# Halves instead of whole chunks in the spectral tower, grouped spectral steps, fp32r row products and no dummy products

### Which function is being tuned?

```python
x = coords @ fc0_w + fc0_b                      # 3 -> 32 channels
x = jnp.transpose(x, (0, 3, 1, 2))
for sw, cw, cb in ((sw0, cw0, cb0), (sw1, cw1, cb1), (sw2, cw2, cb2), (sw3, cw3, cb3)):
    x1 = _spectral_conv(x, sw)                  # rfft2, keep 20x20 modes, mix channels by sw, irfft2
    x2 = jnp.einsum('bchw,oc->bohw', x, cw) + cb[None, :, None, None]
    x = _gelu(x1 + x2)
x = jnp.transpose(x, (0, 2, 3, 1))
x = _gelu(x @ fc1_w + fc1_b)
return (x @ fc2_w + fc2_b)[..., 0]
```

### What was edited?

- A quarter's chunks are now of half the images (8) and four rows, 16 chunks: first eight chunks of one half, then eight of the other. There are still 32 units per layer.
- The spectral stage runs in groups: all `spec` products of one half, those of the other half (256 columns each, where they had 512), then all ten mixes, then all `cols` of the first half, then of the second. VS holds one half (20 ky), so the second half's copies wait until the first half's have left. ACT and DVE share these copies.
- `spec` of the first half waits only for the first half of T.
- `rows` is three fp32r products of high and low parts. ACT writes the high part from PSUM and DVE the low one, where one DVE copy stood.
- UT has four slots, not two. T<-U goes as two DMAs of half the size on two queues; stores of V go in five batches per half on two queues.
- All dummy products are gone. The next layer's first two splits are made within the pixel stage, and its first `conv` stands among the last rows.
- Some buffers lie elsewhere or share their place.

```diff
-        for i in range(PAIRS + 2):
-            if i < PAIRS:
-                yield layer, "lift" if layer == 0 else "spec", i, 0
-            if 1 <= i <= PAIRS:
-                yield layer, "mix", i - 1, 0
-            if i >= 2:
-                yield layer, "cols", i - 2, 0
...
-        yield layer, "warm", 1, WARM_BEFORE_TABLES
...
+        else:
+            for i in range(PAIRS):
+                yield layer, "spec", 0, i
+            yield layer, "conv", 1, 0
+            for i in range(PAIRS):
+                yield layer, "spec", 1, i
+        for i in range(PAIRS):
+            yield layer, "mix", i, 0
...
+        for half in range(2):
+            for i in range(PAIRS):
+                yield layer, "cols", half, i
+        for n in range(UNITS):
...
+            yield layer, "rows", CHUNKS - 2, 0
+            yield layer, "pix", UNITS - 1, 0
+            yield layer, "rows", CHUNKS - 2, 1
+            yield layer + 1, "conv", 0, 0
+            for rows in range(2):
+                yield layer, "rows", CHUNKS - 1, rows
...
-                    if a == 0:
-
-                        for r in range(4):
-                            pe.wait_ge(u_out[r], (q * FORWARD + layer) * (16 * UNITS))
+                    if b == 0:
+
+                        for landed in t_first + t_second:
+                            pe.wait_ge(landed, (q * FORWARD + layer - 1) * (16 * UNITS // U_SLOTS) + (a + 1) * (8 * UNITS // U_SLOTS))
...
-                        mm = pe.matmul(bank[64 * kyh:64 * kyh + 64, :], spec_t[:, :], T[:, 2 * a + kyh, :], start=True, stop=True)
+                        mm = pe.matmul(bank[64 * kyh:64 * kyh + 64, 0:256], spec_t[:, :], T[:, 2 * b + kyh, 256 * a:256 * a + 256],
+                                       start=True, stop=True)
...
-                        pe.matmul(h_banks[kyh][:, :], cols_t[rows, :], GT[rows, a % 2, :], start=True, stop=True).then_inc(h_filled, 1)
-                elif kind == "warm":
-
-                    for n in range(b):
-                        pe.matmul(p_banks[a][:, :], conv_r[:, 0, 0:128], conv_r[:, 0, :], start=True, stop=True)
+                        pe.matmul(cols_banks[b % 2][kyh][:, 0:256], cols_t[rows, :],
+                                  SG[rows, b, 256 * a:256 * a + 256], start=True, stop=True).then_inc(cols_filled, 1)
...
-                    pe.matmul(r_banks[ROWS_AT[stage] % 2][0:80, :], rows_c[:, 0:80], XT[:, a % 2, b, :], start=True, stop=True) \
-                      .then_inc(rows_filled, 1)
+                    for k, (data, table) in enumerate(PRODUCTS):
+                        mm = pe.matmul(r_banks[ROWS_AT[stage] % 2][0:80, :], rows_r[:, table, :], XT_halves[data][:, a % 2, 2 * b:2 * b + 2, :],
+                                       start=(k == 0), stop=(k == 2))
+                    mm.then_inc(rows_filled, 1)
...
+                    if a == 1:
+
+                        for left in (vs_out[ky // 4], first_even[ky // 4]):
+                            act.wait_ge(left, (q * LAYERS + layer) * 32 + (16 if left is vs_out[ky // 4] else 32))
+                    act.activation(VS[:, ky, :], cols_banks[b % 2][0][:, 0:256], ACT.Copy).then_inc(v_even, 1)
...
+                elif kind == "pix":
+                    act.wait_ge(p_filled, q * P_USES + P_AT[stage] + 1)
+                    act.activation(XT_halves[0][:, a // 2 % 2, :, 128 * (a % 2):128 * (a % 2) + 128],
+                                   p_banks[P_AT[stage] % 2][:, :].rearrange("p (r n) -> p r n", r=4), ACT.Copy).then_inc(pix_high, 1)
...
-                    copy = dve.tensor_copy(XT[:, a % 2, :, 128 * b:128 * b + 128], bank[:, :].rearrange("p (r n) -> p r n", r=4))
+                    dve.wait_ge(pix_high, (q * FORWARD + layer) * UNITS + a + 1)
+                    high, low = (x[:, a // 2 % 2, :, 128 * (a % 2):128 * (a % 2) + 128] for x in XT_halves)
+                    copy = dve.tensor_tensor(low, bank[:, :].rearrange("p (r n) -> p r n", r=4), high, ALU.subtract)
```

More of the change, by code:

```diff
@@ L24 @@
 PIX = HEIGHT * WIDTH
-UNITS = 8
+EIGHTHS = 8
+CHUNKS = 2 * EIGHTHS
+UNITS = 2 * CHUNKS
 KYQ = MODES // 4
@@ L58, in tower_stages @@
-        yield layer, "split", 0, 1
-        yield layer, "conv", 0, 1
-        yield layer, "warm", 1, WARM_BEFORE_TABLES
[L61 to L65, removed]
+        if layer == 0:
+            for i in range(PAIRS):
+                yield layer, "lift", i, 0
+        else:
[4 more added lines that the diff above has]
+                yield layer, "spec", 1, i
@@ new lines, in tower_stages @@
+        for i in range(PAIRS):
+            yield layer, "mix", i, 0
+        if layer == 0:
+            for n in range(2):
+                yield layer, "split", n, 0
+                yield layer, "conv", n, 0
+        for half in range(2):
+            for i in range(PAIRS):
+                yield layer, "cols", half, i
+        for n in range(UNITS):
+            if n + 2 < UNITS:
+                yield layer, "split", n + 2, 0
+            elif not last:
+                yield layer + 1, "split", n + 2 - UNITS, 0
+            yield layer, "z", n, 0
@@ L66, in tower_stages @@
             if last:
-                if g == 1 and u >= 1:
-                    yield layer, "fc2", u - 1, 0
+                if n % 4 == 1 and n >= 4:
+                    yield layer, "fc2", n // 4 - 1, 0
                 if n >= 1:
-                    yield layer, "fc1", (n - 1) // GROUPS, (n - 1) % GROUPS
+                    yield layer, "fc1", n - 1, 0
             else:
-                if n >= 5:
-                    yield layer, "rows", (n - 5) // GROUPS, (n - 5) % GROUPS
+                if n >= 4:
+                    yield layer, "rows", (n - 4) // 2, n % 2
@@ L74, in tower_stages @@
                 if n >= 1:
-                    yield layer, "pix", (n - 1) // GROUPS, (n - 1) % GROUPS
-            if n + 2 < UNITS * GROUPS:
-                yield layer, "conv", (n + 2) // GROUPS, (n + 2) % GROUPS
+                    yield layer, "pix", n - 1, 0
+            if n + 2 < UNITS:
+                yield layer, "conv", n + 2, 0
         if last:
-            yield layer, "fc1", UNITS - 1, GROUPS - 1
-            yield layer, "fc2", UNITS - 1, 0
-        else:
-            yield layer, "pix", UNITS - 1, GROUPS - 1
-            yield layer, "rows", UNITS - 2, 3
-            for r in range(4):
-                yield layer, "rows", UNITS - 1, r
+            yield layer, "fc1", UNITS - 1, 0
@@ L88, in uses, with chunk, unit @@
+            yield layer, "fc2", UNITS // 4 - 1, 0
+        else:
+            yield layer, "rows", CHUNKS - 2, 0
[4 more added lines that the diff above has]
+                yield layer, "rows", CHUNKS - 1, rows
+def chunk(c):
+    return c // EIGHTHS, c % EIGHTHS
+def unit(n):
+    half, u = chunk(n // 2)
+    return 2 * half + n % 2, u
 def uses(*kinds, each=1):
@@ L102 @@
 Z_AT, Z_USES = uses("z")
-H_AT, H_USES = uses("cols", "fc1", each=2)
+H_AT, H_USES = uses("fc1", each=2)
+COLS_AT, COLS_USES = uses("cols")
 FORWARD = LAYERS - 1
-V_SLOTS = 5
+BATCHES = 5
+UT_SLOTS = 4
+U_SLOTS = 4
 PRODUCTS = ((0, 0), (0, 1), (1, 0))
@@ L161, in sem @@
         return ctx.enter_context(nc.semaphore(name))
+    with ExitStack() as under:
+        XP = under.enter_context(nc.sbuf_tensor("XP", [128, GROUPS, J, 128], F32))
     T = sb("T", [128, MODES, 512])
[L166 to L169, removed]
+    VS = sb("VS", [128, MODES, 256])
+    U = sb("U", [128, U_SLOTS, 512])
     W = sb("W", [128, PAIRS, KXM * CH])
-    XP = sb("XP", [128, GROUPS, J, 128])
     rows_c, spec_c = sb("rows_c", [128, WIDE]), sb("spec_c", [128, 2, 2, WIDE])
@@ L177, in tower @@
     conv0_w = room.enter_context(nc.sbuf_tensor("conv0_w", [128, 2, 128], F32R))
-    UT = sb("UT", [80, 2, 4, 512])
+    rows_r = room.enter_context(nc.sbuf_tensor("rows_r", [128, 2, 80], F32R))
+    with ExitStack() as under:
+        XT_halves = [under.enter_context(nc.sbuf_tensor(name, [128, 2, 4, 256], F32R)) for name in ("XT_high", "XT_low")]
+    SG = sb("SG", [128, PAIRS, 512])
+    UT = sb("UT", [128, UT_SLOTS, 4, 256])
     Y = sb("Y", [128, 2, 512])
     X = sb("X", [128, GROUPS, 32, 2 * WIDTH])
-    XT = sb("XT", [128, 2, 4, 512])
     XS = room.enter_context(nc.sbuf_tensor("XS", [128, 2, 2, 512], F32R))
@@ L208, in tower @@
     rows_filled, rows_emptied = sem("rows_filled"), sem("rows_emptied")
[L209 to L214, removed]
+    small_begun, high_made, x_split = sem("small_begun"), sem("high_made"), sem("x_split")
+    cols_filled, v_even, v_odd = sem("cols_filled"), sem("v_even"), sem("v_odd")
+    v_in = [sem(f"v_in{k}") for k in range(UT_SLOTS)]
+    vs_out = [sem(f"vs_out{b}") for b in range(BATCHES)]
+    first_even = [sem(f"first_even{b}") for b in range(BATCHES)]
+    first_odd = [sem(f"first_odd{b}") for b in range(BATCHES)]
+    t_first = [sem(f"t_first{k}") for k in range(U_SLOTS)]
+    t_second = [sem(f"t_second{k}") for k in range(U_SLOTS)]
+    pool_begun, sp_begun = sem("pool_begun"), sem("sp_begun")
```

(123 more changed lines are left out.)

110 lines of the change are left out of this document (56 added, 54 removed).

### Where does the old version spend its time?

One profiled execution on the slowest core, in us unless ns is written; L12 is line 12 of the kernel. 1 busy time (PEld: TensorE's weight loads), 2 busy tenths in 40 slices (PEclk: granted clock), 3 DMA queues, 4 the chain that ended last, 5 costly groups with the idle time before them and its releaser, 6 DMA issues.

```text
span 3034.7 us, 70505 instructions
## 1 busy us (share of the span) xinstructions
PE 2693.4 (89%) x26718; PEld 1802.8 (59%) x26718; DVE 1499.4 (49%) x2755; ACT 1076.3 (35%) x1758; POOL 575.2 (19%) x875
## 2 busy tenths in 40 slices
PE   7999999989999999899999998999999867766776
PEld 4757575557575655575757555757565445544554
DVE  3535454335454443353544433545444374767576
ACT  1424243524242335242424352424334521312131
POOL 1122223112222231122222411222224200000000
PEclk9999999989999999799999999999999978888888
DMA  6554543355545333455454335454533300000000
GB/s 154 118 131 107 139 105 112 75 124 107 139 105 144 95 106 80 115 107 136 105 145 99 107 81 124 104 142 102 142 92 111 83 7 1 1 8 0 1 1 8
DMA packets 177094, 277.85 MB, mean 92 GB/s; under 512 B 84496, under 2 KB 106528, under 8 KB 167024
## 3 DMA queue, kind: packets, MB, share of 16 engines
q1 hardware_dynamic: 89328, 197.16, 26.0%
q0 software_dynamic: 87424, 75.99, 11.0%
HBM read 113.23 MB, written 85.98 MB: 66 GB/s over the span
## 4 chain that ended last, share of the span: by engine, by line
PE 71%; DVE 10%; DMA 8%; issue 7%; ACT 3%; POOL 0%; SPq 0%; POOLq 0%; DVEq 0%; ACTq 0%
PE z_bank L424 14%; PE z_bank L413 12%; PE r_bank L436 9%; DMA T<-U 7%; PE h_bank L400 6%; PE r_bank L390 4%; PE h_bank L445 4%; PE p_bank L431 4%; PE p_bank L378 4%; PE d_bank L785 2%; PE p_bank L452 2%; DMA UT<-VS 2%; ACT X L474 2%; PE a_bank L843 1%; DVE stage L1151 1%
## 5 line engine op out<-in xcount | busy, mean ns | idle before, releaser
L474 ACT ACTIVATE X<-z_bank,conv_b 128x512 f32<-128x512 f32 x512 | 351.6, 687 | 701.0 <-PE z_bank L424 701.0
L424 PEld LDWEIGHTS z_bank<-pix_t,UT 80*128 80x128 f32 x4096 | 542.7, 194 | 61.8 <-issue 18.7
L424 PE MATMUL z_bank<-pix_t,UT 80*128 80x128 f32 x4096 | 549.2, 277 | 10.2 <-DMA UT<-VS 10.1
L543 DVE COPY XT<-p_bank 128x512 f32<-128x512 f32 x384 | 264.4, 691 | 518.6 <-PE p_bank L431 518.6
L296 POOL DMA_DIRECT2D T<-U x384 | 245.5, 639 | 983.4 <-ACT U L481 939.3
L413 PE MATMUL z_bank<-XS,conv_r 128*128 128x512 f32 x1152 | 374.5, 434 | 23.0 <-ACT X L474 19.3
L436 PE MATMUL r_bank<-XT,rows_c 128*80 128x512 f32 x768 | 389.5, 595 | 2.0 <-DVE XT L543 2.0
L471 ACT ACTIVATE VS<-h_bank 128x512 f32<-128x512 f32 x320 | 175.1, 595 | 537.8 <-PE h_bank L400 533.9
L520 DVE TENSOR_TENSOR XS<-X,XS 128x512 fp32r<-128x512 f32 (+1 forms) x512 | 352.7, 689 | 17.5
L518 DVE CAST XS<-X 128x512 fp32r<-128x512 f32 (+1 forms) x512 | 248.0, 484 | 138.1 <-PE z_bank L413 137.4
L431 PEld LDWEIGHTS p_bank<-ident,X 128*128 128x128 f32 x1536 | 189.9, 141 | 184.7 <-issue 184.7
(11 more groups left out here) (174 smaller groups left out, 2546.2 us busy)
## 6 DMA issues: line engine op xcount, KB each, us to landing
vd<-VS SPq DMA_DIRECT2D x320, 256.0 KB, 2.7
UT<-vd SPq DMA_DIRECT2D x112, 640.0 KB
T<-U POOLq DMA_DIRECT2D x384, 160.0 KB, 4.9
W<-in_spec_w SPq DMA_DIRECT2D x128, 200.0 KB, 10.4
UT<-VS POOLq DMA_DIRECT2D x320, 32.0 KB, 3.2
XP<-in_x_pix SPq DMA_DIRECT2D x4, 1024.0 KB, 10.4
X<-in_x_planes SPq DMA_DIRECT2D x16, 256.0 KB, 9.3
tok<-Y POOLq DMA_DIRECT2D x128, 8.0 KB, 1.9
```

Of the source, the lines that this page charges most:

```text
L424: mm = pe.matmul(zb[:, 128 * r:128 * r + 128], UT[:, a % 2, r, 128 * b:128 * b + 128], pix_t[:, :], start=False, stop=(r == 3))
L474: act.activation(X[:, b, 4 * a:4 * a + 4, :], z_banks[Z_AT[stage] % 2][:, :].rearrange("p (r w) -> p r w", r=4), ACT.Gelu, bias=conv_b[:, ...
L543: copy = dve.tensor_copy(XT[:, a % 2, :, 128 * b:128 * b + 128], bank[:, :].rearrange("p (r n) -> p r n", r=4))
```

### What were the times without the change?

| | before |
|---|---|
| median of the timed runs | 3029.51 us |
| the profiled execution: time, span | 3036.62 us, 3034.7 us |
| PE busy (share of the span) | 2693.4 us (89%) |
| DVE busy | 1499.4 us (49%) |
| ACT busy | 1076.3 us (35%) |
| POOL busy | 575.2 us (19%) |
| chain that ended last: PE, DVE, DMA, issue | 71%, 10%, 8%, 7% |
| of it: z L424, conv L413, rows L436, DMA T<-U | 14%, 12%, 9%, 7% |
| mean granted TensorE clock | 0.945 of full speed |

### What happened to the run time?

New time over old: 1.0616, so slower.

The kernel became slower: 3217.09 us (median of 4 runs, 3200.68 to 3223.27) against 3028.76 us of the kernel before, measured beside it. The ratio is 1.0616, 95% interval 1.0594 to 1.0637. The forecast was 2910 us.

A forecast was written before the change was run, and what follows sets the result against it. TensorE was taken as the limit in the pixel stage and busy 4.96 of 5 us in the spectral stage. Savings of 46 + 91 + 64 - 64 = 137 us, shaded to 119.5, gave 2910 us, 8 in 10 between 2835 and 3010.

The forecast's parts named there:

- The step that failed: Spectral stage: grouping's two-bank ping-pong with half-length products, plus cols and UT delays, costs 4 us in each of 16 layers, 64 us.
- The way to the other side: Grouped mixes and cols waits without dummies lower the clock: 12 us more per layer, 192 us, 3085 us; slower overall given 0.16.
- The end of a layer: Before a layer's first spectrum: the 7.6 us wait for T goes at each of 12 transitions, saving 91 us.
- The wait before the pixel stage: Fourteen dummies there cover 3.3 us, with a little idle time beside; 4 us saved in each of 16 layers, 64 us.
- Rows as fp32r: Pixel stage: rows takes about 0.74 us instead of 0.86, saving 0.12 us in each of 384 units, 46 us.
- The dummies: Before spectra and the pixel stage: they cost little since they fill waits; what counts is whether the wait goes.
- the two predictions of 64 us, loss and gain: Loss: spectral grouping and second-half cols delays; gain: the wait before the pixel stage; each 4 us in 16 layers.

### Why was the prediction wrong?

**The main cause.** The changed kernel is 188 us slower because it puts all ten mixes of a layer in a row. They are some 1,620 short instructions of TensorE, and these run out: after every 256 of them the engine stands for about 1.8 us until the next 16 KB of code has come, so that 256 take 3.3 to 4.3 us (3.8 us in the median of 76). The ten mixes take 22.8 to 25.7 us, where interleaved with long products the whole spectral stage took 39 to 43 us. Of this waiting there are 164 us in the mixes of the whole tower, against 20 us in front of the same products before. With each mix made of half as many products of twice the columns (half of the weights left unused, the columns streamed the same) the ten mixes took 10.2 us in layers 1 to 3 and the kernel 3015.86 us in a single run, 201 us less, so the whole loss was gone. At most 37 us of the 201 is that such a mix is also cheaper to run (0.66 against 0.89 us in 160 mixes).

**The step that failed** is the sentence that grouping "makes each step a ping-pong of two banks between TensorE and one copying engine", priced together with the wait of the second half of cols at 4 us more in each of 16 layers, 64 us. From a layer's first spectrum to the end of its cols it measured 311 us more, 19 us a layer. The price counted columns and copies and not instructions. The warning stood in a row that the prediction quoted, and only its first number was read: in the spectral stage before, 5 us held 173 products and 172 weight loads, 256 instructions in 3.7 us. The old order was thus at its densest as fast as the supply is in the grouped mixes, and got by because long products stood between the mixes: 1,843 instructions in 34 us over the stage, 256 in 4.7 us. Grouped, 1,620 / 256 = 6.3 packets at 3.8 us come to 24 us, against 22.8 to 25.7 us measured.

With half as many instructions in the mixes the same stretch was 97 us longer than before, or up to 133 us if the cheaper mixes are put back. So the price of 64 us would have been too low without the supply too, but by tens of us and not by 247. It also means that this limit alone does not explain why nothing of the 119.5 us forecast was left: with the loss in the mixes gone, the kernel was only 6 to 13 us faster than the kernel before (3022.31 and 3028.76 us in two sets of runs), and the cheaper mixes alone are worth up to 37 us.

**The way to the other side was named, and for the wrong reason.** The prediction's rival had the clock fall in the grouped mixes, at 3085 us. The clock did fall, to 0.58 in the mixes. But in all 16 layers it was still 1.00 when the first pause began. And with unread wide products between the mixes it was back at 0.93 to 1.00 in most layers, and the mixes took 23.8 us and the kernel 3221.58 us, unchanged. In the mixes the low clock follows the pauses and costs nothing that could be measured. With half the instructions it stayed at 1.00 by itself in 11 of the 12 layers 1 to 3.

**The end of a layer: right.** The wait for T was to go at 12 transitions for 91 us. It went: between the last `z` and the next spectrum 15 us became 5.7 us in layers 0 to 2, 110 us in all. The three changes of quarter took 4.5 us more, which leaves 105.7 us.

**The wait before the pixel stage: moved, not saved.** 4 us were to be saved there in each layer, 64 us. It did shrink, from 4.9 to 1.9 us in layers 1 to 3 and from 5.8 to 1.5 us in layer 0, 53 us in all. But the cols in front of it now wait for the first half's stores to leave VS, 4.2 and 6.1 us for two of them in one layer, and that is part of the 311 us above. And with the dummies gone the first units of the pixel stage run at a clock of 0.56. The first three intervals between units of one layer were 4.3, 4.1 and 3.0 us where they had been 2.7, 2.6 and 2.7 us; the kernel before without its dummies shows the same, 4.3, 4.1 and 2.6 us. Over the 16 layers these first intervals cost 48 us more than before.

**Rows as fp32r: right in direction, too large.** From start to start they took 0.78 us, where 0.74 us was expected and 0.86 us had been before. But the unit as a whole went from 2.89 us to intervals of 2.73 us and of 2.86 or 2.99 us in turn, 2.82 us on the mean in that layer. The VectorE split for the next `conv` now stands behind the low-part subtraction, which itself waits for ScalarE's high part, and `conv` starts up to 0.15 us late. All units behind the first three took 17 us less in sum over the 12 layers that have rows, and not 46 us. The slow first units ate this: the pixel stages are 35.7 us longer in all.

**The dummies: half right.** That they fill waits and cost little was right. What they gave was left out: without them the kernel before took 3095.89 us, 73.6 us more. How much of this the changed kernel would get back from dummies in its own waits was not run; the 48 us of its slow first units are of that kind.

The sum, then, by the traces: -105.7 us at the ends of layers, +35.7 us in the pixel stages, and in the spectral stages +311 us up to the end of cols and -53 us behind it, where the two predictions of 64 us, loss and gain, were to leave nothing.

### What carries over to other kernels?

Count the instructions of a stretch beside its columns: in these mixes TensorE got 256 instructions (products and weight loads) per 3.3 to 4.3 us, and a long run of products shorter than that ran dry. Short products are best mixed with long ones in the order of the program, or made fewer and wider; grouping them by kind takes away the slack in which their code arrives. The sign of it is idle time put down to "issue" that cuts through the middle of a group every 256 instructions of the engine, and that ends each time shortly after a packet on the instruction queue has landed.

### What had not been expected of the hardware

- The pauses come every 256 instructions, at a clock of 0.5 and of 1.0 alike: from burst to burst 3.8 us in the median in the changed kernel and 4.0 us with wide products between the mixes, where the clock was high (there some of the places pass without a pause, and the distance is then 512). The only packets moved by DMA in that time were those of code (0.02 busy share). So neither the array's clock nor other traffic sets them.
- The places are fixed in the program. The first burst of the mixes held 376, 325, 291 and 257 records in layers 0 to 3, the same to the instruction in each of the four quarters. What was stored ahead of the group did not carry it further, though 14 us of spectra with some 170 products and weight loads stood before it.
- A packet of code started 1.0 to 2.1 us after the burst before it began, took 0.9 to 1.4 us in the layer shown, and its code ran 1.2 to 1.6 us after it had landed. That looks as if a block is asked for only when the one before it begins to run, so that a round trip and not a transfer rate sets the pace. This is read from the order of events; no run varied it.
- A clock held up artificially may be worth nothing: 321 us less at the lower level gave no time back, so what it had sped up lay in front of waits. In the kernel before, at other places, up to 39 dummies a layer were worth 73.6 us.
- While GpSimd clears buffers for the next part of the kernel (549.4 to 563.8 us), a VectorE cast that otherwise takes 0.42 us lasts 12.63 us and ends when the clearing does, and TensorE waits 8.74 us for it. In the other three quarters the longest cast beside the clearing took 2.7 to 4.7 us, and in the kernel before 4.0 to 6.8 us. That the clearing holds it up is argued from these times; no run left the clearing out. The timeline of the kernel after:

```profile
551.42 12.63 DVE L618 CAST XS<-X 128x512 fp32r<-128x512 f32 x1 [1.69 <-PE z_bank L495]
...
563.25 0.52 POOL L383 MEMSET gwT<- 128x512 f32 x1
...
564.92 1.62 PE L495 MATMUL z_bank<-XS,conv_r 128*128 128x512 f32 x3 [8.74 <-DVE XS L620]
```
